# Two attention stages of a decoder written as one loop over sixteen batches

## The chip, the core and the metric

One core of a Trainium2 chip. The time is that of one execution of the whole program on the device, in microseconds; the kernel before took 1897.43 us in the median of three runs (1896.21 to 1898.41).

## What is computed

Two decoder layers over x (16 batches of 112 rows, 256 wide) with a context of 375 rows a batch. Only the first two steps of layer 0 and the head of the third matter here:

```
sim  = x x^T / 16, causal;  A = top 8 of each row
attn = softmax(where(A, q k^T / sqrt(32), -1e9)),   q, k = x Wq^T, x Wk^T
x1   = layernorm(x + gelu((mix x + (1 - mix) attn x) gain + bias) scale)
x2   = layernorm(x1 + softmax((x1 Wq' + bq) (ctx Wk')^T / 16) (ctx Wv' + bv) Wo' + bo)
logits = x2 Wr + br;   xn = layernorm(x2) ln_g + ln_b      (top-1 experts use both)
```

The experts scatter the rows xn to slots sorted by expert. Everything after that is not touched.

## The kernel before, in words

Each stage is a function with a Scope (its tiles and semaphores; leaving it clears the semaphores and sets a barrier of all engines) and one program per engine. Within an engine everything runs in the order written; semaphores tie the engines together.

`similarity_attention` (L96): four rounds (`Fori`), four batches u in each. Each engine does one operation for all four batches, then the next. TensorE (L203): for each batch x x^T (L215) and both projections (L219), then scores (L224), transposes of the probabilities (L227), messages (L230). ScalarE (L232): copies of the projections (L244), exponential (L248), copies (L252), Gelu (L255). VectorE (L257): mask, top 8, adjacency, scores (L277 to L305), the blend with x, gain and bias (L307 to L324), the residual (L327), the layer norm (`layer_norms`, L73: bn_stats, bn_aggr, an addition, the normalisation), with the root on GpSimd (`rstd`, L90). The next round's first matmul waits for the last round's normalised tile (L213). x1 goes to DRAM.

`context_attention` (L336): eleven loads of weights, the products Wq Wk^T and Wv Wo^T (L473 to L485), then again four rounds of four: transposes of x1 (L494), query (L500), scores against the context (L506), row maximum (L584), exponential (L557), transposes (L511) and their copy on VectorE (L587), values (L517), output projection (L523), residual and layer norm (L594 to L601), transposes of x2 (L529), router (L534, L607), second layer norm, gain and bias on GpSimd (L464, L468). x2, logits and xn go to DRAM, 16 stores each. The context is loaded four batches ahead, rows and columns, 375 KB each.

`top1_experts` (L623): loads logits and rows back (L679, L680), fills the scatter's target with zeros (L683), finds places on VectorE (L809 to L854), scatters 16 times on GpSimd (L737) once the zeros are written and the rows there, loads the first rows of slots (L687) and begins its matmuls (L757).

Two lines say how a round holds together:

```
pe.wait_ge(loaded[u], ld)
pe.wait_ge(s["out"], free)     # L213: the tile of the round before is normalised
```

Of the kernel before, what the change touches and what calls it, by code (L numbers as in the profile page):

```python
# [7 lines left out]
ALU = mybir.AluOpType  # L8
# [49 lines left out]

def layer_norm(nc, dve, s, n, x, out, stats, agg, eps=LN_EPS, ln="ln"):  # L60

    nc.vector.bn_stats(stats, x).then_inc(s[ln + "_stats"], 1)
    dve.wait_ge(s["weights"], 16)
    dve.wait_ge(s[ln + "_stats"], n)
    nc.vector.bn_aggr(agg[:, 0:2], stats).then_inc(s[ln + "_aggr"], 1)
    dve.wait_ge(s[ln + "_aggr"], n)
    nc.vector.tensor_scalar(agg[:, 2:3], agg[:, 1:2], eps, None, ALU.add).then_inc(s[ln + "_vare"], 1)
    dve.wait_ge(s[ln + "_rstd"], n)
    return nc.vector.tensor_scalar(out, x, agg[:, 0:1], agg[:, 3:4], ALU.subtract, ALU.mult)  # L70

def layer_norms(nc, dve, s, counts, x, out, stats, agg, done, ln="ln"):  # L73

    units = range(len(counts))
    for u in units:
        nc.vector.bn_stats(stats[:, u, :], x[:, u, :]).then_inc(s[ln + "_stats"], 1)
    for u in units:
        dve.wait_ge(s["weights"], 16)
        dve.wait_ge(s[ln + "_stats"], counts[u])  # L80
        nc.vector.bn_aggr(agg[:, u, 0:2], stats[:, u, :]).then_inc(s[ln + "_aggr"], 1)
# [14 lines left out]
def similarity_attention(nc, ps, a, x1):  # L96

    U = 4
    N = B // U  # L100
    H = 32
    SCORE = float(H) ** -0.5
    x_rows, x_cols = a["x"], a["x_T"].rearrange("(k p) (b s) -> p k b s", p=128, b=B)
    with Scope(nc) as m:
        wqk = m.sb("a_wqk", [128, DK, 2 * H])
        ident = m.sb("a_ident", [S, S])
        causal = m.sb("a_causal", [S, S])
        gain = m.sb("a_gain", [S, D])
        bias = m.sb("a_bias", [S, D])
        logs = m.sb("a_logs", [S, 2])  # L110
        mix = m.sb("a_mix", [S, 9])
        mhalf = m.sb("a_mhalf", [S, 1])
        xa = m.sb("a_x", [S, U, D])
        xt = m.sb("a_xt", [128, U, DK, S])
        qk = m.sb("a_qk", [H, U, 2, S])
        sim = m.sb("a_sim", [S, U, S])
        top = m.sb("a_top", [S, U, 8])
        rep = m.sb("a_rep", [S, U, S])
        new = m.sb("a_new", [S, U, S])
        adj = m.sb("a_adj", [S, U, S])  # L120
        off = m.sb("a_off", [S, U, S])
        sc1 = m.sb("a_sc1", [S, U, S])
        sc2 = m.sb("a_sc2", [S, U, S])
        nmax = m.sb("a_nmax", [S, U])
        prob = m.sb("a_prob", [S, U, S])
        psum_row = m.sb("a_rowsum", [S, U])
        rinv = m.sb("a_rinv", [S, U])
        rmix = m.sb("a_rmix", [S, U])
        probt = m.sb("a_probt", [S, U, S])
        xmix = m.sb("a_xmix", [S, U, D])  # L130
        bl1 = m.sb("a_bl1", [S, U, D])
        bl2 = m.sb("a_bl2", [S, U, D])
        bl3 = m.sb("a_bl3", [S, U, D])
        dlt = m.sb("a_dlt", [S, U, D])
        res = m.sb("a_res", [S, U, D])
        stats = m.sb("a_stats", [S, U, 6])
        agg = m.sb("a_agg", [S, U, 4])
        xo = m.sb("a_xo", [S, U, D])
        s = m.sems("a", "mhalf weights ident0 ident caus0 caus mixa mixb mixc mixd mix sim qk qk_sb masked top rep new adj off score"
                   " sc1 sc2 nmax prob probt probt_sb rinv rmix msg xmix bl1 bl2 bl3 gelu res"  # L140
                   " ln_stats ln_aggr ln_vare ln_rstd out")
        loaded = [m.sem(f"a_loaded{u}") for u in range(U)]
        stored = [m.sem(f"a_stored{u}") for u in range(U)]

        with nc.Block() as block:
            @block.sync
            def _(sp):
                sp.dma_start(wqk[:, :, 0:H], a["L0_attn_W_q_T"].rearrange("(k p) h -> p k h", p=128)).then_inc(s["weights"], 16)
                sp.dma_start(wqk[:, :, H:2 * H], a["L0_attn_W_k_T"].rearrange("(k p) h -> p k h", p=128)).then_inc(s["weights"], 16)
                sp.dma_start(gain[:, :], a["L0_attn_gain"].partition_broadcast(S)).then_inc(s["weights"], 16)  # L150
                sp.dma_start(bias[:, :], a["L0_attn_bias"].partition_broadcast(S)).then_inc(s["weights"], 16)
                sp.dma_start(logs[:, 0:1], a["L0_attn_log_mix"].partition_broadcast(S)).then_inc(s["weights"], 16)
                sp.dma_start(logs[:, 1:2], a["L0_attn_log_scale"].partition_broadcast(S)).then_inc(s["weights"], 16)

                sp.sem_inc(s["out"], U)
                for u in range(U):
                    sp.sem_inc(stored[u], 16)

                def hold(sem, count):

                    sp.wait_ge(s["weights"], 96)
                    sp.wait_ge(sem, count)

                def store(it, done):
                    for u in range(U):
                        hold(s["out"], done[u])
                        sp.dma_start(x1[it * U + u], xo[:, u, :]).then_inc(stored[u], 16)

                for u in range(U):
                    sp.dma_start(xa[:, u, :], x_rows[u]).then_inc(loaded[u], 16)  # L170
                    sp.dma_start(xt[:, u, :, :], x_cols[:, :, u, :]).then_inc(loaded[u], 16)
                with sp.Fori(0, N - 1) as it:
                    n = turns(sp, it, U)
                    for u in range(U):
                        hold(s["qk"], n[u])
                        sp.dma_start(xt[:, u, :, :], x_cols[:, :, it * U + U + u, :]).then_inc(loaded[u], 16)
                    for u in range(U):
                        hold(s["res"], n[u])
                        sp.dma_start(xa[:, u, :], x_rows[it * U + U + u]).then_inc(loaded[u], 16)
                    store(it, turns(sp, it, U, ahead=1))  # L180
                store(N - 1, [N * U + u + 1 for u in range(U)])
                for u in range(U):
                    sp.wait_ge(stored[u], 16 * (N + 1))

            @block.gpsimd
            def _(pool):
                nc.gpsimd.memset(ident[:, :], 0.0).then_inc(s["ident0"], 1)
                nc.gpsimd.memset(causal[:, :], 0.0).then_inc(s["caus0"], 1)
                pool.wait_ge(s["ident0"], 1)
                nc.gpsimd.affine_select(out=ident[:, :], in_=ident[:, :], compare_op=ALU.not_equal, fill=1.0,  # L190
                                        base=0, pattern=[[-1, S]], channel_multiplier=1).then_inc(s["ident"], 1)
                pool.wait_ge(s["caus0"], 1)

                nc.gpsimd.affine_select(out=causal[:, :], in_=causal[:, :], compare_op=ALU.is_gt, fill=NEG,
                                        base=0, pattern=[[-1, S]], channel_multiplier=1).then_inc(s["caus"], 1)
                nc.gpsimd.memset(mhalf[:, :], -0.5).then_inc(s["mhalf"], 1)
                pool.wait_ge(s["mhalf"], 1)
                with pool.Fori(0, N) as it:
                    n = turns(pool, it, U)
                    for u in range(U):  # L200
                        rstd(nc, pool, s, n[u], agg[:, u, :], mhalf[:, :])

            @block.tensor  # L203
            def _(pe):
                pe.wait_ge(s["weights"], 96)
                pe.wait_ge(s["ident"], 1)
                with pe.Fori(0, N) as it:
                    n = turns(pe, it, U)
# [49 lines left out]
            def _(dve):  # L258
# [14 lines left out]
                with dve.Fori(0, N) as it:  # L273
# [54 lines left out]
                    for u in range(U):  # L328
                        dve.wait_ge(s["res"], n[u])
                        if u == 0:  # L330
                            for v in range(U):
                                dve.wait_ge(stored[v], dve.snap(it * 16 + 16))
# [2114 lines left out]
```

## Time and profile before

| | us |
|---|---|
| median of the runs | 1897.43 |
| the profiled execution | 1894.73 |
| its span, first to last instruction | 1893.0 |
| similarity attention | 0 to 116.7 |
| context attention, with its prologue | 119.4 to 293.3 |
| header of the experts, to the first matmul | 296.0 to 338.3 |
| everything after | 338.3 to 1893.0 |

### The profile page before, as it was taken

How to read it: one execution, taken by the hardware profiler on the slowest of the kernel's cores; microseconds unless marked ns; L12 is line 12 of the kernel's file. 1: busy time of each engine (PE TensorE's matmuls, PEld its weight loads, DVE VectorE, ACT ScalarE, POOL GpSimd, SP SyncE). 2: the span in 40 equal slices, each digit the busy share in tenths (PEclk: the TensorE clock that was granted, in tenths of full speed). 3: DMA queues.
4: the chain of work that ended last, by engine and by line, in shares of the span. 5: the costliest groups of instructions: out<-in, count | busy, mean ns of one | idle time of the engine just before them, and what ended most of it. 6: DMA issues, size and time to landing. Idle time of an engine off the chain costs nothing. (4 is left out here: it accounts for less than half of the span.)

```text
span 1893.0 us, 28616 instructions
## 1 busy us (share of the span) xinstructions
PE 1503.7 (79%) x9790; PEld 1089.7 (58%) x9790; DVE 900.6 (48%) x2544; ACT 719.4 (38%) x2169; POOL 582.8 (31%) x590
## 2 busy tenths in 40 slices
PE   4536870899467777548999999999699999999996
PEld 3325760799456555424555555555466677776664
DVE  5643452122158899616777777777513111111242
ACT  2212320122027777714767666766521111221110
POOL 0002224000356777503544444444332400002500
PEclk7667875899767999757999999999889999999998
DMA  2133418799400000037777667767570114440100
GB/s 65 48 97 103 142 59 264 239 341 348 147 13 11 16 14 9 11 104 217 213 201 209 191 193 206 203 201 206 174 218 22 42 48 143 144 138 27 37 14 20
DMA packets 191886, 241.22 MB, mean 127 GB/s; under 512 B 30445, under 2 KB 179033, under 8 KB 191251
## 3 DMA queue, kind: packets, MB, share of 16 engines
q1 hardware_dynamic: 182802, 229.29, 39.7%
q0 software_dynamic: 8960, 10.35, 1.9%
q8 instruction: 70, 1.15, 0.2%
q14 instruction: 54, 0.43, 0.1%
HBM read 172.75 MB, written 69.82 MB: 128 GB/s over the span
## 5 line engine op out<-in xcount | busy, mean ns | idle before, releaser
L1538 POOL TENSOR_TENSOR f_sc<-f_sc,f_mask 112x1500 f32<-112x1500 f32 x64 | 198.9, 3108 | 292.0 <-DVE f_sc L1813 292.0
L1722 ACT ACTIVATE f_sc<-f_sc,f_nmax 112x375 f32<-112x375 f32 x256 | 153.9, 604 | 7.2 <-DVE f_nmax L1821 7.2
L1629 PEld LDWEIGHTS ps<-f_ident,f_sc 112*125 112x125 f32 x768 | 96.0, 192 | 81.9 <-issue 63.5
L2308 DVE TENSOR_TENSOR g_h<-ps,g_sil 128x448 f32<-128x448 f32 x64 | 40.0, 625 | 205.8 <-ACT g_sil L2181 205.7
L1629 PE MATMUL ps<-f_ident,f_sc 112*125 112x112 f32 x768 | 118.7, 292 | 13.8 <-ACT f_pt L1715 7.0
L2181 ACT ACTIVATE g_sil<-ps 128x448 f32<-128x448 f32 x64 | 34.8, 543 | 249.0 <-PE ps L2076 249.0
L1813 DVE TENSOR_TENSOR f_sc<-ps,f_rel_in 112x750 f32<-112x750 f32 x128 | 115.3, 933 | 23.8 <-PE ps L1574 23.7
L1821 DVE CUSTOM_DVE_ANT_0 f_sc<-f_sc,ps 112x375 f32<-112x375 f32 x256 | 122.8, 536 | 0.0
L1715 ACT ACTIVATE f_pt<-ps 125x448 f32<-125x448 f32 x192 | 96.3, 534 | 69.5 <-PE ps L1629 69.2
L2076 PE MATMUL ps<-xt,sg 128*128 128x448 f32 x256 | 108.5, 547 | 0.9 <-ACT g_yd L2197 0.6
L2076 PE MATMUL ps<-xt,su 128*128 128x448 f32 x256 | 107.7, 544 | 0.0
L1593 PE MATMUL ps<-f_pe,f_qr 32*112 32x375 f32 x512 | 90.3, 549 | 17.2 <-DVE f_sc L1813 13.7
L2090 PE MATMUL ps<-sd,g_h 128*128 128x256 f32 x448 | 101.6, 379 | 0.0
L2090 PEld LDWEIGHTS ps<-sd,g_h 128*128 128x128 f32 x448 | 85.3, 190 | 21.0 <-issue 10.9
L1842 DVE COPY f_rel_out<-ps 112x750 f32<-112x750 f32 x64 | 60.1, 940 | 75.0 <-PE ps L1593 75.0
L1203 ACT ACTIVATE d_sc<-d_sc,d_shift 112x112 f32<-112x112 f32 x256 | 95.4, 377 | 0.0
L1574 PE MATMUL ps<-f_kt,f_qc 32*112 32x375 f32 x512 | 86.4, 532 | 9.4 <-DVE f_vm L1869 4.5
L1028 POOL TENSOR_TENSOR d_rel<-d_coef,d_rp 112x448 f32<-112x448 f32 x96 | 88.4, 942 | 6.9 <-DVE d_rp L1369 6.8
L767 PEld LDWEIGHTS ps<-c_xt,c_w 128*128 128x128 f32 x672 | 81.0, 198 | 2.7 <-issue 1.7
L767 PE MATMUL ps<-c_xt,c_w 128*128 128x128 f32 x672 | 81.3, 281 | 1.1 <-ACT c_xt L797 1.1
L2076 PEld LDWEIGHTS ps<-xt,su 128*128 128x128 f32 x256 | 49.3, 193 | 48.4 <-issue 48.4
L2346 DVE TENSOR_TENSOR g_rh<-ps,g_sil 128x282 f32<-128x282 f32 x64 | 28.9, 452 | 100.1 <-ACT g_sil L2213 100.1
(372 smaller groups left out, 3094.6 us busy)
## 6 DMA issues: line engine op xcount, KB each, us to landing
c_w<-in_L_ffn_W SPq DMA_DIRECT2D x42, 1024.0 KB, 6.4
rel<-f_rel_out SPq DMA_DIRECT2D x64, 658.0 KB, 4.3
f_rel_in<-rel SPq DMA_DIRECT2D x64, 656.2 KB, 6.0
g_rg<-in_L_ffn_rg SPq DMA_DIRECT2D x8, 1024.0 KB, 11.4
g_ru<-in_L_ffn_ru SPq DMA_DIRECT2D x8, 1024.0 KB, 12.5
g_rd<-in_L_ffn_rd SPq DMA_DIRECT2D x8, 1024.0 KB, 10.7
b_ct<-in_ctx_T SPq DMA_DIRECT2D x16, 375.0 KB
b_cr<-in_ctx SPq DMA_DIRECT2D x16, 375.0 KB
```

Of the source, the lines that this page charges most:

```text
L767: mm = nc.tensor.matmul(ps[:, bank, col:col + MT], w1[:, u, k, f * 128:(f + 1) * 128], xt[:, u, k, :], start=k == 0, stop=k == DK - 1)
L1028: nc.gpsimd.tensor_tensor(out[:, p, r, :, :].rearrange("p (j e) s -> p j e s", j=2), ordered(coef[:, u, :, k])[:, r, :, :].unsqueeze(3).br ...
L1203: op = nc.scalar.activation(sc[:, b % 2, r, g, :], sc[:, b % 2, r, g, :], ACT.Exp, bias=shift[:, b % 2, 4 * r + g:4 * r + g + 1], accum_ou ...
L1538: nc.gpsimd.tensor_tensor(part, part, mask[:, n % 2, :].unsqueeze(1).broadcast_to([S, 4, C]), ALU.mult).then_inc(s["mul"], 1)
L1593: mm = nc.tensor.matmul(ps[0:S, r, 0:C], qr[rows, b % 2, j, e, :], pe_t[rows, j, :], start=True, stop=True)
L1629: mm = nc.tensor.transpose(ps[0:CP, t, r * S:(r + 1) * S], sc[:, 4 * g + r, c * CP:(c + 1) * CP], ident[:, :])
L1715: nc.scalar.activation(out, src.rearrange("p (k s) -> p k s", s=S), ACT.Copy).then_inc(s["drained"], 1)
L1722: op = nc.scalar.activation(sc[:, h, :], sc[:, h, :], ACT.Exp, bias=nmax[:, h:h + 1], scale=-1.0, accum_out=rsum[:, b % 2, head:head + 1])
L1813: nc.vector.tensor_tensor(sc[:, part, :], ps[0:S, 2 * half:2 * half + 2, 0:C], rel_in[:, g, 2 * half:2 * half + 2, :], ALU.add).then_inc(s ...
L1821: op = nc.vector.tensor_tensor_reduce(sc[:, h, :], sc[:, h, :], ps[0:S, MASK_BANK, 0:C], scale=-1.0, scalar=3.0e38, op0=ALU.add, op1=ALU.m ...
L2076: mm = nc.tensor.matmul(ps[:, u % 2 + bank, 0:HALF], wt[:, k, f * 128:(f + 1) * 128], xt[:, k, cols], start=k == 0, stop=k == DK - 1)
L2090: mm = nc.tensor.matmul(ps[:, 4 + i // 2, i % 2 * D:(i % 2 + 1) * D], h[:, f % 2, i * 128:(i + 1) * 128], sd[:, f, :], start=f == 0 and i ...
```

## The change

`similarity_attention` and `context_attention` go; `fused_attention` takes their place, without loops: n runs from -3 to 15 in Python, and each engine's program has a fixed order in each n for the batches p = n+3, q = n+2, r = n+1, t = n that exist (`live`). The inputs x, x^T and the context are loaded four batches ahead. x1 never leaves SBUF; logits and xn are written to tiles (`lg0`, `xn0`) that an outer Scope holds for the experts. The arithmetic is the same but for its order: gain and bias are applied to x on GpSimd ahead of the message (`xg0`, `xg`), bvo is added to x1 there (`xbias`), and the copy of the transposed probabilities moves from VectorE to ScalarE.

```
 SP   weights of similarity, load_x(0), gain, bias, logs; 4 context weights, load_x(1), 7 small;
      load_x(2), load_x(3), load_ctx(0..3), zero fill of xs (was L683)
+     for n in range(-3, B):
+         if live(n + 2 + U): wait qk, res, xg0 of n + 2;  load_x(n + 2 + U)
+         if live(n + 1 + U): wait pc of n + 1;            load_ctx(n + 1 + U)
+         if live(n + 1):     wait x2 of n + 1;            store x2[n + 1]
 POOL memsets, ident, causal, zero; waits wa, mix, wb
+     n2(v); xg0(p); xrow(v); xg(p); rstd ff(t); rstd a(q); xbias(q); rstd ln(r)      # v = n - 1
 PE
+                for n in range(-3, B):
+                    if live(r):
+                        context_scores(r)
+                    if live(q):
+                        message(q)
+                    if live(p):
+                        similarity(p)
+                    if live(t):
+                        turn_routed(t)
+                    if live(r):
+                        turn_context(r)
+                    if live(p):
+                        score(p)
+                    if p == 0:
+                        combined_weights()
+                    if live(r):
+                        context_values(r)
+                    if live(t):
+                        route(t)
+                    if live(r):
+                        project_out(r)
+                    if live(q):
+                        turn_rows(q)
+                    if live(p):
+                        turn_adjacent(p)
+                    if live(q):
+                        query(q)
 ACT
+     Exp prob(r); Copy qk(p); Copy pt(r); Copy xot(t); Gelu dlt(q); Copy pc(r); Exp aprob(p);
+     [p == 0: Copy wqk, bqk]; Copy xt(q); Copy aprobt(p); Identity qt(q) x2
 DVE
+     cmax(r); bl1(q); bl(q); sim(p); top(p); bn_stats2(t); rep(p); bn_aggr2(t); new(p); add2(t);
+     adj(p); res(q); off(p); moments a(q); sc1(p); sc2(p); amax(p); [p == 0: bvrep, bvo, wvo];
+     normalised x1(q); normalised n1(t); rinv(r); h2(r); moments ln(r); lgall(t); ainv(p); rmix(p);
+     normalised x2(r)
```

The lists of POOL, ACT and DVE give one operation per name, each behind the waits on its inputs; for example

```diff
+                def context_scores(b):
+                    pe.wait_ge(s["q_sb"], b + 1)
+                    pe.wait_ge(got_ct[b % U], 16 * (b // U + 1))
+                    if b:
+                        pe.wait_ge(s["prob"], b)
...
+                    if live(q):
+                        act.wait_ge(s["bl"], q + 1)
+                        nc.scalar.activation(dlt[:, q % 2, :], bl[:, q % 2, :], ACT.Gelu).then_inc(s["gelu"], 1)
...
+                    if live(q):
+                        dve.wait_ge(s["gelu"], q + 1)
+                        nc.vector.scalar_tensor_tensor(res[:, j, :], dlt[:, j, :], mix[:, 7:8], xa[:, q % U, :], ALU.mult, ALU.add).then_inc(s["res"], 1)
...
-                sp.dma_start(lg[:, :, :], logits.rearrange("b s e -> s b e")).then_inc(s["logits"], 16)
-                sp.dma_start(xrow[:, :, :], xn.rearrange("b s d -> s b d")).then_inc(s["rows"], 16)
-
-                sp.wait_ge(s["zero"], 1)
-                sp.dma_start(xs.rearrange("(n p) d -> p n d", p=MT), zero[:, :].unsqueeze(1).broadcast_to([MT, NT, D])).then_inc(s["zeroed"], 16)
...
-                pool.wait_ge(s["zeroed"], 16)
-                pool.wait_ge(s["rows"], 16)
...
-        similarity_attention(nc, ps, a, x1)
-        context_attention(nc, ps, a, x1, x2, xn, logits0)
-        top1_experts(nc, ps, a, logits0, xn, xs0, ys0, slot0, gate0)
+        with Scope(nc) as m:
+            lg0, xn0 = m.sb("lg0", [S, B, E]), m.sb("xn0", [S, B, D])
+            fused_attention(nc, ps, a, x2, xs0, lg0, xn0)
+            top1_experts(nc, ps, a, lg0, xn0, xs0, ys0, slot0, gate0)
```

## Rows read from the trace of the kernel before

**Rows 1.** Busy time by engine (instructions), TensorE's granted clock, DMA; 0 to 293.3 us

```profile
0.00:293.30 293.30, 169.96 (x924) 136.82 (x924) 136.64 (x571) 77.11 (x213) 48.95 (x93) 0.74 0.29 85
```

**Rows 2.** Timeline: start, us, engine, line, operation [idle before], first matmuls of rounds

```profile
34.23 1.09 PE L215 MATMUL ps<-a_xt 128*112 128x112 f32 x4 [9.44 <-DVE a_xo L87]
...
61.48 0.90 PE L215 MATMUL ps<-a_xt 128*112 128x112 f32 x3 [9.43 <-DVE a_xo L87]
...
155.91 5.22 PE L506 MATMUL ps<-b_ct,b_qt 128*112 128x375 f32 x16
...
190.36 5.22 PE L506 MATMUL ps<-b_ct,b_qt 128*112 128x375 f32 x16
```

**Rows 3.** Timeline of TensorE's matmuls, three stages

```profile
38.88 0.65 PE L215 MATMUL ps<-a_xt 128*112 128x112 f32 x4
...
40.33 0.65 PE L215 MATMUL ps<-a_xt 128*112 128x112 f32 x4
...
196.92 0.58 PE L511 MATMUL ps<-b_ident,b_prob 112*125 112x112 f32 x3 [0.36 <-ACT b_prob L557]
...
197.33 5.52 PE L517 MATMUL ps<-b_pt,b_cr 125*128 125x112 f32 x48
...
202.69 3.62 PE L523 MATMUL ps<-b_wvo,b_pc 128*112 128x256 f32 x16
...
655.75 1.74 PE L1105 MATMUL ps<-d_xt,d_wq 128*128 128x112 f32 x8
...
671.58 1.06 PE L1105 MATMUL ps<-d_xt,d_wq 128*128 128x112 f32 x8
```

**Rows 4.** Timeline of ScalarE: the softmax's sum after the scores of rows 2

```profile
192.88 0.20 ACT L557 ACTIVATION_READ_ACCUMULATOR b_prob<-ps,b_nmax 112x1 f32 x1
```

**Rows 5.** Groups by line, 0 to 260 us: busy us, mean ns, idle before

```profile
L327 DVE SCALAR_TENSOR_TENSOR a_res<-a_dlt,a_mix,a_x 112x256 f32<-112x256 f32 x16 | 6.7, 481 | 0.0
...
L548 ACT ACTIVATE b_xt<-ps 128x224 f32<-128x224 f32 x16 | 5.7, 357 | 20.5 <-PE ps L494 20.3
...
L255 ACT ACTIVATE a_dlt<-a_bl 112x256 f32<-112x256 f32 x16 | 5.7, 417 | 16.2 <-DVE a_bl L324 16.2
...
L77 DVE BATCH_NORM_STATS2 a_stats<-a_res 112x6 f32<-112x256 f32 x16 | 5.6, 415 | 0.5
...
L305 DVE TENSOR_REDUCE a_nmax<-a_sc 112x1 f32<-112x112 f32 x16 | 3.2, 267 | 0.0
```

**Rows 6.** Timeline of ScalarE, table loads of similarity attention

```profile
6.63 1.28 ACT L239 ACT_TABLE_LOAD   x1
...
7.93 0.20 ACT L239 ACTIVATE a_mix<-a_mix 112x1 f32<-112x1 f32 x1
...
49.05 1.28 ACT L255 ACT_TABLE_LOAD   x1
```

**Rows 7.** Busy time by engine, 640 to 720 us, in the relation stage

```profile
640.00:720.00 80.00, 56.21 (x628) 46.47 (x627) 73.00 (x193) 59.55 (x240) 57.04 (x76) 0.94 0.05 14
```

**Rows 8.** Timeline of the prologue of context attention

```profile
119.44 0.41 SPq L397 DMA_DIRECT2D b_wq<-in_L_xattn_Wq  x1
...
130.64 2.05 PE L476 MATMUL ps<-b_wk,b_wq 128*128 128x256 f32 x4 [24.00 <-DVE b_bvrep L571]
...
137.62 0.38 ACT L541 ACTIVATE b_wqk<-ps 128x256 f32<-128x256 f32 x1 [27.23 <-PE ps L482]
```

**Rows 9.** Timeline of the expert stage's header

```profile
296.03 0.35 SPq L679 DMA_DIRECT2D c_lg<-logits  x1
...
298.72 0.29 DVE L809 TENSOR_REDUCE c_mx<-c_lg 112x16 f32<-112x128 f32 x1 [12.48 <-DMA c_lg<-logits]
...
308.41 0.17 DVE L847 CAST slot<-c_slotf 112x16 int32<-112x16 f32 x1
...
312.77 1.19 POOL L737 DMA_INDIRECT xs<-c_xrow,slot  x1 [15.34 <-DMA xs<-c_zero]
...
338.30 0.66 PE L757 MATMUL ps<-c_ident,c_xt_rows 128*128 128x128 f32 x2 [36.61 <-DMA c_xt_rows<-xs]
```

More of the change, by code:

```diff
@@ L357, in context_attention @@
         ones = m.sb("b_ones", [128, S])
+        zero = m.sb("b_zero", [MT, D])
         bvrep = m.sb("b_bvrep", [128, DK, S])
@@ L374, in context_attention @@
-        pt = m.sb("b_pt", [CP, U, CC, S])
-        pc = m.sb("b_pc", [128, U, DK, S])
-        h1 = m.sb("b_h1", [S, U, D])
-        h2 = m.sb("b_h2", [S, U, D])
-        stats = m.sb("b_stats", [S, U, 6])
+        qk = m.sb("b_qk", [HA, 2, 2, S])
+        sim = m.sb("b_sim", [S, 2, S])
+        top = m.sb("b_top", [S, 2, 8])
+        rep = m.sb("b_rep", [S, 2, S])
+        new = m.sb("b_new", [S, 2, S])
+        adj = m.sb("b_adj", [S, 2, S])
+        off = m.sb("b_off", [S, 2, S])
+        sc1 = m.sb("b_sc1", [S, 2, S])
@@ L385, in context_attention, with live @@
         n2 = m.sb("b_n2", [S, U, D])
-        n3 = m.sb("b_n3", [S, U, D])
-        lg = m.sb("b_lg", [S, U, E])
-        s = m.sems("b", "weights ident0 ident ones mhalf bvrep pre pre_sb xt xt_sb q q_sb score nmax prob pt pt_sb rinv pc pc_sb"
-                   " o h1 h2 ln_stats ln_aggr ln_vare ln_rstd x2 x2t x2t_sb lgp lg ff_stats ff_aggr ff_vare ff_rstd n1 n2 n3")
-        loaded = [m.sem(f"b_loaded{u}") for u in range(U)]
+        s = m.sems("b", "wa wb zero ident0 ident caus0 caus ones mhalf mixa mixb mixc mixd mix bvrep pre pre_sb sim qk qk_sb masked top rep new adj off"
+                   " score sc1 sc2 amax aprob aprobt aprobt_sb ainv rmix xg0 xg msg bl1 bl gelu res a_stats a_aggr a_vare a_rstd x1 xbias"
+                   " xt xt_sb q q_sb cscore cmax prob pt pt_sb rinv pc pc_sb o h2 ln_stats ln_aggr ln_vare ln_rstd x2"
+                   " x2t x2t_sb lgp lg ff_stats ff_aggr ff_vare ff_rstd n1 n2 n3 zeroed")
+        got_x = [m.sem(f"b_got_x{u}") for u in range(U)]
+        got_ct = [m.sem(f"b_got_ct{u}") for u in range(U)]
+        got_cr = [m.sem(f"b_got_cr{u}") for u in range(U)]
         stored = [m.sem(f"b_stored{u}") for u in range(U)]
+        def live(b):
+            return 0 <= b < B
         with nc.Block() as block:
@@ L441, in _ @@
-                store(N - 1, [N * U + u + 1 for u in range(U)])
-                for u in range(U):
-                    sp.wait_ge(stored[u], 48 * (N + 1))
+                    sp.dma_start(tile[:, :], a[name].partition_broadcast(S)).then_inc(s["wb"], 16)
+                sp.dma_start(wr[:, :, :], a["L0_ffn_Wr"].rearrange("(k p) e -> p k e", p=128)).then_inc(s["wb"], 16)
+                load_x(2)
+                load_x(3)
+                for b in range(U):
+                    load_ctx(b)
+                sp.wait_ge(s["zero"], 1)
@@ new lines, in _, with similarity @@
+                pe.wait_ge(s["wa"], 96)
+                pe.wait_ge(s["ident"], 1)
+                def similarity(b):
+                    u = b % U
+                    pe.wait_ge(got_x[u], 32 * (b // U + 1))
+                    if b:
+                        pe.wait_ge(s["pre_sb"], 6)
+                        pe.wait_ge(s["masked"], b)
+                        pe.wait_ge(s["sc1"], b)
+                    for k in range(DK):
+                        mm = nc.tensor.matmul(ps[0:S, SIM, 0:S], xat[:, u, k, :], xat[:, u, k, :], start=k == 0, stop=k == DK - 1)
+                    mm.then_inc(s["sim"], 1)
+                    for j in range(2):
+                        for k in range(DK):
+                            mm = nc.tensor.matmul(ps[0:HA, QK, j * 128:j * 128 + S], wa[:, k, j * HA:(j + 1) * HA], xat[:, u, k, :], start=k == 0, stop=k == DK - 1)
+                    mm.then_inc(s["qk"], 1)
@@ new lines, in score, with turn_adjacent @@
+                def score(b):
+                    pe.wait_ge(s["qk_sb"], b + 1)
+                    nc.tensor.matmul(ps[0:S, QK, 256:256 + S], qk[:, b % 2, 0, :], qk[:, b % 2, 1, :], start=True, stop=True).then_inc(s["score"], 1)
+                def turn_adjacent(b):
+                    pe.wait_ge(s["aprob"], b + 1)
+                    if b:
+                        pe.wait_ge(s["bl1"], b)
+                    nc.tensor.transpose(ps[0:S, MSG, 0:S], aprob[:, b % 2, :], ident[:, :]).then_inc(s["aprobt"], 1)
@@ new lines, in turn_rows, with query @@
+                def turn_rows(b):
+                    pe.wait_ge(s["x1"], b + 1)
+                    pe.wait_ge(s["pre_sb"], 6)
+                    if b:
+                        pe.wait_ge(s["q_sb"], b)
+                    for k in range(DK):
+                        mm = nc.tensor.transpose(ps[:, XT, k * S:(k + 1) * S], x1[:, b % U, k * 128:(k + 1) * 128], ident[:, :])
+                    mm.then_inc(s["xt"], 1)
+                def query(b):
+                    pe.wait_ge(s["xt_sb"], b + 1)
+                    for j in range(DK):
+                        for k in range(DK):
+                            mm = nc.tensor.matmul(ps[:, XT, 256 + j * S:256 + (j + 1) * S], wqk[:, k, j * 128:(j + 1) * 128], xt[:, b % 2, k, :], start=k == 0, stop=k == DK - 1)
+                    mm.then_inc(s["q"], 1)
@@ new lines, in context_scores, with turn_context @@
+                def context_scores(b):
+                    pe.wait_ge(s["q_sb"], b + 1)
+                    pe.wait_ge(got_ct[b % U], 16 * (b // U + 1))
+                    if b:
+                        pe.wait_ge(s["prob"], b)
+                    for k in range(DK):
+                        mm = nc.tensor.matmul(ps[0:S, CTX, 0:C], qt[:, b % 2, k, :], ct[:, b % U, k, :], start=k == 0, stop=k == DK - 1)
+                    mm.then_inc(s["cscore"], 1)
+                def turn_context(b):
+                    pe.wait_ge(s["prob"], b + 1)
+                    if b:
+                        pe.wait_ge(s["pt_sb"], b)
+                    for c in range(CC):
+                        mm = nc.tensor.transpose(ps[0:CP, PT, c * S:(c + 1) * S], prob[:, b % 2, c * CP:(c + 1) * CP], ident[:, :])
+                    mm.then_inc(s["pt"], 1)
@@ new lines, in context_values @@
+                def context_values(b):
+                    pe.wait_ge(s["pt_sb"], b + 1)
+                    pe.wait_ge(got_cr[b % U], 16 * (b // U + 1))
+                    if b:
+                        pe.wait_ge(s["h2"], b)
+                    for j in range(DK):
+                        for c in range(CC):
+                            mm = nc.tensor.matmul(ps[:, PC, j * S:(j + 1) * S], cr[:, b % U, c, j * 128:(j + 1) * 128], pt[:, b % 2, c, :], start=c == 0, stop=c == CC - 1)
+                    mm.then_inc(s["pc"], 1)
@@ new lines, in project_out, with turn_routed @@
+                def project_out(b):
+                    pe.wait_ge(s["pc_sb"], b + 1)
+                    for k in range(DK):
+                        mm = nc.tensor.matmul(ps[0:S, PC, 256:512], pc[:, b % 2, k, :], wvo[:, k, :], start=k == 0, stop=k == DK - 1)
+                    mm.then_inc(s["o"], 1)
+                def turn_routed(b):
+                    pe.wait_ge(s["x2"], b + 1)
+                    if b:
+                        pe.wait_ge(s["lg"], b)
+                    for k in range(DK):
+                        mm = nc.tensor.transpose(ps[:, ROUTE, k * S:(k + 1) * S], xo[:, b % U, k * 128:(k + 1) * 128], ident[:, :])
+                    mm.then_inc(s["x2t"], 1)
@@ L566, in _ @@
             @block.vector
             def _(dve):
-                dve.wait_ge(s["weights"], 176)
-                dve.wait_ge(s["ones"], 1)
-                for k in range(DK):
-                    nc.vector.tensor_scalar(bvrep[:, k, :], ones[:, :], bv[:, k:k + 1], None, ALU.mult).then_inc(s["bvrep"], 1)
-                dve.wait_ge(s["pre"], 1)
-                nc.vector.tensor_tensor(bvo[:, :], ps[0:S, 6, 0:D], bo[:, :], ALU.add).then_inc(s["bvrep"], 1)
-                for j in range(DK):
-                    nc.vector.tensor_copy(wvo[:, j, :], ps[:, 2 + j, 0:D]).then_inc(s["pre_sb"], 1)
@@ new lines, in _ @@
+                dve.wait_ge(s["mix"], 2)
+                nc.vector.reciprocal(mix[:, 1:2], mix[:, 8:9]).then_inc(s["mix"], 1)
+                dve.wait_ge(s["mix"], 3)
+                nc.vector.tensor_scalar(mix[:, 2:3], mix[:, 1:2], -1.0, 1.0, ALU.mult, ALU.add).then_inc(s["mix"], 1)
+                nc.vector.tensor_scalar(mgain[:, :], gain[:, :], mix[:, 1:2], None, ALU.mult).then_inc(s["mix"], 1)
+                dve.wait_ge(s["mixd"], 1)
+                nc.vector.tensor_tensor(mix[:, 7:8], mix[:, 6:7], mix[:, 5:6], ALU.add).then_inc(s["mix"], 1)
@@ new lines, in _, with moments @@
+                dve.wait_ge(s["mix"], 6)
+                dve.wait_ge(s["caus"], 1)
+                def moments(ln, n, x, stats, agg):
+                    nc.vector.bn_stats(stats, x).then_inc(s[ln + "_stats"], 1)
+                    dve.wait_ge(s[ln + "_stats"], n)
+                    nc.vector.bn_aggr(agg[:, 0:2], stats).then_inc(s[ln + "_aggr"], 1)
+                    dve.wait_ge(s[ln + "_aggr"], n)
+                    nc.vector.tensor_scalar(agg[:, 2:3], agg[:, 1:2], LN_EPS, None, ALU.add).then_inc(s[ln + "_vare"], 1)
@@ L668, in top1_experts @@
         y = m.sb("c_y", [MT, U, D])
-        s = m.sems("c", "logits rows zero zeroed rank thr tno before0 before ones ident0 ident mx eq eqr first oh dif ex se gate cnt"
+        s = m.sems("c", "rank thr tno before0 before ones ident0 ident mx eq eqr first oh dif ex se gate cnt"
                    " cum more tiles start base pos pos2 pos3 slotf slot past whof who scattered xt xt_sb h0 h1 ha hv y y_sb")
@@ L720, in _ @@
             def _(pool):
-                nc.gpsimd.memset(zero[:, :], 0.0).then_inc(s["zero"], 1)
                 nc.gpsimd.memset(ident[:, :], 0.0).then_inc(s["ident0"], 1)
```

701 lines of the change are left out of this document (266 added, 435 removed).

## The prediction, made before the change was built

> **What bounds the kernel now.** I read the page first: the chain that ended last lies in later stages, so it says nothing of this change. Then the busy time of the engines in the stretch that the change rewrites, then the timeline there, then the header of the expert stage. In 293.3 us TensorE is busy 170.0, VectorE 136.6, ScalarE 77.1, GpSimd 49.0, at a granted clock of 0.74 [rows 1]: per batch (16 of them) 10.6, 8.5, 4.8 and 3.1 us, against 18.3 us of time. No engine is the bound; the reader is to see how little of each stretch is shared. The timeline says why: a round of four batches walks through one engine after another. In similarity attention it begins at 34.23 and again at 61.48, 27.25 us, and the first matmul of each has waited 9.4 us for the last normalisation of the round before; in context attention from 155.91 to 190.36, 34.45 us [rows 2]. Together 15.4 us a batch. The rest of the time up to the first expert matmul at 338.30 is two prologues, two barriers, and a header that ends in a scatter [rows 8, 9].
>
> **The change, part by part.** Both attentions become one written-out loop of 19 steps. A full step n does the similarity front of batch p=n+3, its message and normalisation for q=n+2, the context attention of r=n+1 and the routing of t=n. Every engine works through a fixed order, so the length of a step is the longest loop through these orders. I follow it from the context scores of one step to those of the next, TensorE at its high level (2.4 GHz).
>
> 1. TensorE, in order: context scores 1.31 (5.22 for four batches) [rows 2], message 0.45 (two of the records that take 3.62/16), similarity with its projections 1.45 (38.88 to 40.33), two transposes 0.27 (three take 0.41, from 196.92 to the next work) [rows 3]: 3.48. The softmax is hidden here: in the old order its sum is read out by 193.08, 2.72 after the scores began [rows 2, 4].
> 2. Transposes of the probabilities until ScalarE can start, 0.58 [rows 3]. Their copy moves from VectorE to ScalarE: 336 columns, between the 0.36 of 224 columns [rows 5] and the 0.54 that it would be if time went with columns; I take 0.46.
> 3. ScalarE, in order: copy for the router 0.33, then a table load 1.28, then Gelu 0.42 [rows 5, 6]. Before, Gelu came once for four batches; now the exponential and Gelu alternate in every step, which makes two loads a step. A load starts when the instruction ahead ends, not when Gelu's data come (Gelu's load ran at 49.05, with no idle time before it) [rows 6]; here the data are there first, so the whole load lies on the path. After the load of 6.63 ends, at 7.91, the function starts at 7.93, so I add nothing to it. The Trainium skill (ScalarE: Activation LUTs, section "What ACT_TABLE_LOAD costs") puts a drain of 1.38 us behind each load; by that the sum would be 19 us longer, and the start at 7.93 does not agree. The second load, ahead of the similarity's exponential, is covered by VectorE's work of point 4; without that cover it costs 1.28 again.
> 4. VectorE: residual 0.51 with its hand-over, the mask's tensor_scalar 0.20, the moments 0.42 and two small ones at 0.17 (ends 0 and 0.27, the reduction's row) [rows 5]; then three similarity operations of 0.27, in whose time GpSimd takes the root; then the normalisation 0.39 (a 256-column operation of the kind in rows 5). Sum 2.7.
> 5. Turning x1: transposes 0.51 with hand-over, copy 0.36, query 1.06 for eight records at the high level [rows 3, 5], two projections on ScalarE at half a copy's columns, 0.60, and hand-overs 0.2. Sum 2.7.
>
> Step = 3.48 + 0.58 + 0.46 + 2.03 + 2.7 + 2.7 = 11.9 us. Off this path and costed at nothing: context values, output projection and router (TensorE is otherwise idle during points 3 and 4), the second layer norm (VectorE, after the normalisation of x1 while TensorE turns it), and the three 256-column operations moved to GpSimd. If TensorE is slow, the projection delays the turning of x1 and that cover goes. VectorE loses three 256-column operations per batch and the copy, so it needs under 8.5 us of the 11.9; GpSimd gains three, still below half; ScalarE gets about 7.
>
> **Ends for the step.** At the low level (1.2 GHz) the same steps cost up to twice: query 1.74 against 1.06 [rows 3]; scores, message, similarity and transposes doubled. That is 11.9 + 3.5 + 0.3 + 0.3 + 0.7, about 16.7. From below: no copy beyond 0.36, small operations at 0.1, 11.4. I take 12.4, near the high end of the clock: TensorE's 8.2 us of matmuls at that level is 69% of the step, and the relation stage, busy 56.2 of 80 us with short waits, was granted 0.94 [rows 7]; 6% of a step at half speed is about 0.5 us.
>
> **Head, tail, header.** Now the first weights land, the mixing constants are made, and the context weights follow in the same queue. In the old stage those eleven loads took 11.2 us from first issue to first use, and the combined weights 7.0 (130.64 to 137.62) [rows 8]. In the new queue their first issue comes after eight others (0.5 us each), so: 5 + 11.5 + 7.0 + 1.5 for copies = 25 us, when step -2 starts. Step -2 lacks scores, routing, point 2: 11.9 - 1.3 - 0.3 - 1.0 = 9.3. Steps -1 to 12, 14 of them, at 12.4: 173.6. Step 13 has no similarity, so that the softmax's 2.72 sets its point 1: 11. Step 14 is the context chain alone: 2.7 + 1.0, values 1.5 (5.52/4 and a hand-over), copy 0.4, projection 1.1, sum, moments, root and normalisation 2.4, waits 0.3: 9.4. Step 15 is a layer norm and two operations of 256 columns on GpSimd, 3.6. Barrier 1.3, taken within 1 and 3. The expert stage starts at 233.2, before at about 296.
>
> In the header, logits and rows are already in SBUF: VectorE began 2.4 us after the stage did, waiting for the load, and the scatter, ready at 308.58, waited until 312.77 for the zero fill [rows 9]. Both go: 6.5 us. The zero fill (one DMA, and a memset) moves into the attention stage, behind the first four context loads and ahead of the later prefetch in SP's queue; batch 4's rows, queued behind it, are first needed near 60 us, so I cost it at nothing, up to 5 us if it holds them back. SP loses four small transfers a batch. The scatter itself stays: 16 issues on GpSimd, now the whole of the header after the places are known; the first expert matmul follows the first issue by 25.5 us (312.77 to 338.30) [rows 9] and comes at 233.2 + 10.3 + 25.5 = 269.0. Before: 338.3. Gain 69.3; one more barrier, for the outer scope, gives back 0.7. The later stages are the same code.
>
> The profiled execution took 1894.73 us; minus 68.6 gives 1826. The median of the runs is 1897.43, 2.7 longer, so **1829**. A measurement of this kernel tells about 0.2% (3.8 us) from no change.
>
> **Rivals.**
> A. The clock. Five hand-overs a step leave TensorE idle some 0.4 to 1.4 us each, the longest while VectorE makes x1. If the level drops at that gap in every step, query and scores of the next run low: +0.7, +1.3, message +0.45, and at most the similarity's +1.45, so 14.4 to 15.8 a step, 1857 to 1877; in half the steps 1843. For it: in the relation stage it was 0.94 and not 1, and in the whole stretch 0.74 [rows 1, 7], but there with waits of 9 us [rows 2]. Against: at the low level TensorE would be busy nearly all of a step, and the relation stage, at 70%, fell only now and then. The Trainium skill, TensorE: Matmul & The Clock Gate, section "A second HAM failure mode: psum-queue depth-cycling", says that short idle times between groups of matmuls can be enough to make the clock swing; the 0.94 speaks for little of it. Chance 0.2.
> B. A table load costs more than its row: if ScalarE stood still as long again after it, 14 steps × 1.28 = 18, 1847. For it only the rule of point 3; against it the start at 7.93 [rows 6]. Chance 0.05.
> C. Slower. Nothing loops any more, so every instruction of 19 steps is fetched once. If an engine's supply held each step up, it decides from 68.6/14 = 4.9 us a step; at 6 us, 84 - 69 = +15, 1913. Against: the expert stage is already written out, and its first matmuls follow one another. Chance 0.03.
> D. The overlap is not got: an order in one queue that I read as harmless closes a second loop, and a step is as long as the 15.4 of now. Then 3 × 14 = 42 of the gain goes, 1871. Against: I followed each wait in the four orders and found none. Chance 0.07.
>
> The forecast itself, step 11.4 to 13.2, has 0.65. Its own range is 1812 to 1842; the head can be 4 off either way. To hold 8 in 10 it must take in half of A and B: 1808 to 1858. Faster by over 0.2%: forecast, A, B, D, 0.95; within 0.2%: the worst of A, with the low level throughout (16.7: 1829 + 60, and some 7 in head and tail), 0.02; slower 0.03.
>
> **What would show it.** Starts of the context scores 12 to 12.5 us apart; Gelu right after a load of 1.28, VectorE's residual waiting for it; 32 or so loads; granted clock above 0.9 between 35 and 220 us; first combined weight near 17 us; the scatter issued 10 us after the expert stage starts; first expert matmul near 269. A step above 13.5, a low clock, or scores waiting on a DMA would make it wrong.

## The result, and the profile after

The kernel after the change takes 1856.15 us in the median of 4 runs (1854.44 to 1858.7), beside 1897.74 for the kernel before on the same chip: a ratio of 0.977, interval 0.975 to 0.979. The forecast was 1829. The direction holds; of the 68.6 us forecast, 38.6 came between the two profiled executions (spans 1893.0 and 1854.4). The other 30.0 are what the experiments had to find. Lines are those of the kernel after: L331 context scores, L313 turning of x1, L321 query, L358 projection, L431 Gelu.

Busy time by engine over the steps from the first context scores to those of step 13, with the granted clock behind the counts, then over the drain, the steps from there to the expert stage, in which the batches run out (set beside [rows 1]):

```profile
35.40:228.80 193.40, 155.41 (x779) 112.75 (x779) 113.11 (x429) 91.25 (x209) 70.71 (x107) 0.82 0.27 78
...
228.80:259.80 31.00, 19.54 (x76) 13.30 (x76) 11.33 (x36) 7.63 (x17) 8.41 (x14) 0.67 0.04 11
```

14 steps in 193.38 us (scores of 35.40 to those of 228.78, below) are **13.81 us a step**, where the prediction took 12.4. 0.82 was granted, not over 0.9. TensorE's timeline over one step, with what it waited for:

```profile
119.01 2.79 PE L331 MATMUL ps<-b_ct,b_qt 128*112 128x375 f32 x4 [0.69 <-ACT b_qt L454]
121.59 1.05 PE L288 MATMUL ps<-b_xa,b_aprobt 112*112 112x256 f32 x2
...
129.68 0.41 PE L313 MATMUL ps<-b_ident,b_x 112*128 112x112 f32 x2 [1.21 <-DVE b_x L486]
...
130.54 1.15 PE L321 MATMUL ps<-b_xt,b_wqk 128*128 128x112 f32 x8 [0.35 <-ACT b_xt L447]
132.38 2.51 PE L331 MATMUL ps<-b_ct,b_qt 128*112 128x375 f32 x4 [0.69 <-ACT b_qt L454]
...
143.03 0.64 PE L313 MATMUL ps<-b_ident,b_x 112*128 112x112 f32 x2 [1.21 <-DVE b_x L486]
...
144.11 2.05 PE L321 MATMUL ps<-b_xt,b_wqk 128*128 128x112 f32 x8 [0.26 <-ACT b_xt L447]
```

The scores, 5.22 for four batches before [rows 2], so 1.31 each, now take 2.79 and 2.51, the message behind them 1.05. From the next similarity to the query this step runs at the high level: query 1.15, against 1.06 and 1.74 in [rows 3]. Ahead of the scores lie two pauses: 1.21 us while VectorE makes x1, 0.69 while ScalarE makes qt; no other in this step is over 0.35. About one step in three, as at 143.03, is low from the turning of x1 on (query 2.05). The same by stretches, with the clock:

```profile
119.01:121.80 2.79, 2.79 (x5) 1.53 (x6) 0.50 (x1) 0.00 (x0) 2.46 (x4) 0.51 0.42 138
121.80:128.30 6.50, 6.01 (x41) 4.80 (x40) 4.25 (x17) 4.64 (x9) 0.57 (x1) 0.95 0.01 4
128.30:132.38 4.08, 1.82 (x13) 1.30 (x12) 3.37 (x15) 1.89 (x7) 2.27 (x4) 1.00 0.66 167
132.38:134.90 2.52, 2.52 (x5) 1.41 (x6) 0.50 (x1) 0.00 (x0) 2.44 (x4) 0.57 0.45 151
```

0.51 and 0.57 for the scores, 0.95 and 1.00 for the rest: the clock falls to its 1.2 GHz level once a step, behind the pauses (the stretch that holds both, 128.30 to 132.38, still reads 1.00), and is back at 2.4 when similarity begins. That is rival A. Its price here is 2.1 us a step (13.75 from step 0 on, against 11.68 in the first experiment): 1.0 to 1.3 in the scores in every step, the rest in the message and, in some, the query.

ScalarE and VectorE at the table load, and the residual that waits for it (set beside [rows 5, 6]):

```profile
111.26 0.45 ACT L425 ACTIVATE b_pt<-ps 125x336 f32<-125x336 f32 x1 [0.33 <-PE ps L340]
...
111.98 1.28 ACT L431 ACT_TABLE_LOAD   x1
...
113.27 0.42 ACT L431 ACTIVATE b_dlt<-b_bl 112x256 f32<-112x256 f32 x1
...
113.72 0.48 DVE L526 SCALAR_TENSOR_TENSOR b_res<-b_dlt,b_mix,b_xa 112x256 f32<-112x256 f32 x1 [1.72 <-ACT b_dlt L431]
```

The copy of the probabilities takes 0.45 (0.46 taken), Gelu starts where its load ends (111.98 and 1.28, 113.27), and the residual has waited 1.72 for it. The header (set beside [rows 9]):

```profile
259.88 0.29 DVE L758 TENSOR_REDUCE c_mx<-lg 112x16 f32<-112x128 f32 x1 [2.70 <-PEq L35]
...
270.34 1.19 POOL L687 DMA_INDIRECT xs<-xn,slot  x1 [9.30 <-DVE slot L796]
...
289.13 0.93 POOL L687 DMA_INDIRECT xs<-xn,slot  x1 [0.30 <-issue]
294.42 1.29 SPq L640 DMA_DIRECT2D c_xt_rows<-xs  x3
...
297.84 0.66 PE L707 MATMUL ps<-c_ident,c_xt_rows 128*128 128x128 f32 x2 [34.70 <-DMA c_xt_rows<-xs]
```

The first scatter is issued 10.5 us after the stage starts (259.84), the first expert matmul follows 27.5 later (25.5 in [rows 9]). It comes at 297.84, not at 269.0. Of these 28.8 us, the steps are 14 x 1.41 = 19.7, the drain from step 13 to the expert stage 5.8 (31.1 against 25.3; its clock was 0.67), the head 1.1, the header 2.2. Another 1.2 goes behind it, in stages that are the same code.

### The profile page after: what moved, and what is told of

Same layout as the page of the kernel before. It is cut to its first block and busy times, and to the rows that moved or that the text cites. A ratio compares the mean times of both kernels' runs of the same rounds, so it can differ in the third digit from the quotient of the medians.

```text
span 1854.4 us, 27967 instructions
## 1 busy us (share of the span) xinstructions
PE 1525.2 (82%) x9790; PEld 1090.1 (59%) x9790; DVE 899.7 (49%) x2481; ACT 753.9 (41%) x2206; POOL 620.3 (33%) x635
```

## The experiments

Times below are medians, ratios are to the kernel before, timed beside each, and steps are means over the 13 from the scores of step 0 to those of step 13 (the kernel after: 13.75). The code behind the relation stage's first transfer took 1394 to 1407 us in the profiled executions of all these kernels, so small effects are read at the first expert matmul and not at the time.

**Both pauses filled.** Theory: the pauses let the clock fall. Rival: the scores are slow for another reason.

```
+def keep_busy(b, count):
+    pe.wait_ge(s["masked"], min(b + 3, B))
+    for i in range(count):
+        nc.tensor.matmul(ps[0:S, SIM, 256:512], pc[:, b % 2, i % DK, :], wvo[:, i % DK, :], start=True, stop=True)
...
 project_out(r)
+keep_busy(r, 2)
...
 query(q)
+keep_busy(r, 1)
```

> Three matmuls whose result nothing reads are added per step: two behind the projection, while VectorE makes x1, one behind the query, while ScalarE makes qt. Nothing of the outputs changes. Each is half of the projection's 1.12 us at the high clock, 0.56. Clock theory: TensorE is released from its pauses of 1.2 and 0.7 us, the granted clock from 35.4 to 229 us goes from 0.82 to at least 0.95, the scores from 2.84 to 1.31 us, the step from 13.81 to 12.2 to 12.5, the time to 1832 to 1838. Rival, the scores are slow for another reason (reads of PSUM, transfers beside them): scores still 2.5 to 2.8, the time 1856 to 1864.

Measured: 1825.57 us (1823.72 to 1827.94), ratio 0.962 (0.960 to 0.965), step 11.68. The timeline over one step, L381 being the added matmuls, and then engines and clock from 50 to 175 us:

```profile
108.01 1.52 PE L331 MATMUL ps<-b_ct,b_qt 128*112 128x375 f32 x4 [0.26 <-ACT b_qt L463]
...
111.42 0.49 PE L340 MATMUL ps<-b_ident,b_prob 112*125 112x112 f32 x3
...
114.40 0.49 DVE L535 SCALAR_TENSOR_TENSOR b_res<-b_dlt,b_mix,b_xa 112x256 f32<-112x256 f32 x1 [1.71 <-ACT b_dlt L440]
...
115.62 1.03 PE L381 MATMUL ps<-b_wvo,b_pc 128*112 128x256 f32 x4
117.00 0.41 PE L313 MATMUL ps<-b_ident,b_x 112*128 112x112 f32 x2 [0.35 <-DVE b_x L495]
...
118.84 0.60 PE L381 MATMUL ps<-b_wvo,b_pc 128*112 128x256 f32 x2
119.70 1.52 PE L331 MATMUL ps<-b_ct,b_qt 128*112 128x375 f32 x4 [0.26 <-ACT b_qt L463]
```

```profile
50.00:175.00 125.00, 110.04 (x669) 82.85 (x667) 85.94 (x331) 70.25 (x159) 54.55 (x83) 1.00 0.33 96
```

The pauses are 0.35 and 0.26, the scores 1.52, the clock 1.00. Matmuls whose results nobody reads make the kernel some 30 us faster. The time is somewhat below the forecast of 1832 to 1838, because the clock is worth 2.1 us a step and not the 1.4 that I had taken from the forecast's own step; the drain shrinks with it, to 26.1 (201.48 to 227.54).

**One pause filled.** The same with the matmuls behind the projection alone, and then with the one behind the query alone.

```
 project_out(r)
+keep_busy(r, 2)
```

> Only the two idle matmuls behind the projection, in the pause for x1. Clock theory with this pause as the cause: scores mostly at 1.31, step 12.3 to 12.8, time 1835 to 1843. If the pause behind the query counts as much, the step stays above 13 and the time above 1848. Rival without the clock: 1856 to 1862.

```
 query(q)
+keep_busy(r, 1)
```

> Only the one idle matmul behind the query, in the 0.7 us in which ScalarE makes qt. If the pause for x1 is the cause: step 13.5 to 13.9, time 1852 to 1858. If this last pause is what lets the clock fall just ahead of the scores: scores near 1.31, time 1835 to 1843.

Measured: 1830.04 (ratio 0.965, 0.962 to 0.967), step 11.94, and 1834.14 (0.967, 0.964 to 0.970), step 12.42. Both beat their forecasts. With the long pause filled, of the scores of steps 0 to 13 three are slow (2.51, 2.60 and 2.70), with the short one filled eight are above 1.52. From 50 to 175 us, first with x1's pause filled, then with the other:

```profile
50.00:175.00 125.00, 106.01 (x633) 80.46 (x632) 84.02 (x322) 67.77 (x156) 53.67 (x82) 0.97 0.32 93
```

```profile
50.00:175.00 125.00, 103.43 (x584) 76.03 (x583) 80.90 (x310) 65.26 (x150) 53.22 (x81) 0.92 0.32 93
```

The kernel after, the same stretch:

```profile
50.00:175.00 125.00, 100.59 (x507) 72.59 (x508) 73.19 (x279) 58.78 (x135) 46.86 (x71) 0.83 0.29 82
```

So it is not one pause: with only the short one left three of 14 steps are slow, with only the long one left eight, with both all of them (0.97, 0.92 and 0.83). The expectations had set one pause against the other as the cause; neither is it alone.

**The same matmuls where there is no pause.** The rival that is left: not the pauses count but how much TensorE does in all.

```
 turn_routed(t)
+keep_busy(r, 3)          # into bank PT, from r = 2
 turn_context(r)
```

> Three idle matmuls per step as in the run with both pauses filled, but put where TensorE has no pause: between the routing transposes and the transposes of the probabilities. If the pauses let the clock fall, it falls as before: scores 2.5 to 2.84, the step 13.8 plus 0.9 to 2.0 (1.7 us of matmuls at the high level, 0.74 of them hidden, as the probabilities are ready 0.74 before their transposes start), time 1868 to 1884. If only the amount of TensorE's work counts, wherever it lies: scores 1.52, step 11.7 plus 0.9 to 1.2, time 1838 to 1845.

Measured: 1868.65 (1862.44 to 1880.8; ratio 0.981, 0.978 to 0.984), step 15.02. TensorE's timeline around one step (L380 the added matmuls), and the stretch from 50 to 175 us:

```profile
140.62 2.84 PE L331 MATMUL ps<-b_ct,b_qt 128*112 128x375 f32 x4 [0.69 <-ACT b_qt L461]
...
146.88 1.46 PE L380 MATMUL ps<-b_wvo,b_pc 128*112 128x256 f32 x6
...
153.75 0.41 PE L313 MATMUL ps<-b_ident,b_x 112*128 112x112 f32 x2 [1.21 <-DVE b_x L493]
...
156.44 1.52 PE L331 MATMUL ps<-b_ct,b_qt 128*112 128x375 f32 x4 [0.69 <-ACT b_qt L461]
```

```profile
50.00:175.00 125.00, 102.69 (x507) 75.38 (x508) 66.41 (x252) 53.31 (x124) 42.73 (x65) 0.82 0.26 75
```

0.82, and of the scores of steps 0 to 13 all but one at 2.5 to 2.84 (156.44 is that one). TensorE still waits 1.21 us for x1 (153.75). As much added work as in the first experiment, in another place, gives nothing back and costs its own time. That rival falls: the amount of work in a step does not decide. Whether single pauses count or their share of the step is not told apart by these runs.

**Without Gelu.** Both loads of a step go.

```
-nc.scalar.activation(dlt[:, q % 2, :], bl[:, q % 2, :], ACT.Gelu)
+nc.scalar.activation(dlt[:, q % 2, :], bl[:, q % 2, :], ACT.Copy)
```

> Gelu becomes a plain copy, so both table loads of each step go (1.28 us each); the kernel leaves out the Gelu of the similarity attention. The residual no longer waits for the load, so x1 comes 1.3 us earlier in the step and the pause behind the projection almost closes. By the chain alone (scores slow for another reason): step 13.81 less 1.28, 12.5, time about 1838. By the clock theory the pause goes and the clock with it: step 10.9 to 11.5, time 1815 to 1825.

Measured: 1801.23 (1792.46 to 1806.49), ratio 0.949 (0.945 to 0.953), step 10.26, scores 1.52. This kernel leaves out the Gelu. TensorE goes from the projection (112.79, 1.12) to the turning of x1 (113.88) without a pause; the pause of 0.69 behind the query is still there, and the scores behind it are at the high level all the same:

```profile
112.79 1.12 PE L358 MATMUL ps<-b_wvo,b_pc 128*112 128x256 f32 x4
113.88 0.41 PE L313 MATMUL ps<-b_ident,b_x 112*128 112x112 f32 x2
...
116.57 1.52 PE L331 MATMUL ps<-b_ct,b_qt 128*112 128x375 f32 x4 [0.69 <-ACT b_qt L454]
```

Against the step with a high clock, 11.68, that is 1.42 less: the load's 1.28 and little more. So the load lies on the path once, as the prediction's point 3 has it, and it is also what makes the long pause. The step is 0.6 us below the low end of its forecast, 10.9.

**The load under the scores.** If the pause is made by the load, an order that hides the load should close it without added work.

```
 TensorE   +message(q)  context_scores(r)  -message(q)  similarity(p) ...
 VectorE   +bl1(q), bl(q)  cmax(r)  -bl1(q), bl(q)  sim(p) ...
 ScalarE   +Gelu(q)  prob(r)  qk(p)  pt(r)  xot(t)  -Gelu(q)  pc(r) ...
```

> Only order changes, nothing of the computation: TensorE's message goes ahead of the context scores, VectorE's two steps on it ahead of the maximum, ScalarE's Gelu ahead of the context exponential, so that its table load lies under the scores (ScalarE waits 3.5 us there in the kernel after the change). The residual then waits for nothing (1.72 us before), the message fills the 0.7 us in which qt is made, and TensorE has hardly a pause. If the clock falls because of the pauses: scores at 1.31 to 1.52, step 10.2 to 10.8 (with TensorE at some 10 us of work nearly the bound), time 1802 to 1812. If a high clock needed the added matmuls themselves: scores at 2.8, step 11.9 to 12.5, time 1826 to 1836. If the second load of the exponential's table comes into the path: step 11.3 to 11.9, time 1818 to 1828.

Measured: 1814.25 (1812.57 to 1819.76), ratio 0.956 (0.953 to 0.959), step 10.54. The timeline of one step:

```profile
98.55 1.28 ACT L418 ACT_TABLE_LOAD   x1
...
98.59 1.52 PE L331 MATMUL ps<-b_ct,b_qt 128*112 128x375 f32 x4 [0.26 <-ACT b_qt L454]
...
99.93 0.42 ACT L418 ACTIVATE b_dlt<-b_bl 112x256 f32<-112x256 f32 x1
...
100.36 1.28 ACT L421 ACT_TABLE_LOAD   x1
...
102.28 0.48 DVE L526 SCALAR_TENSOR_TENSOR b_res<-b_dlt,b_mix,b_xa 112x256 f32<-112x256 f32 x1
...
106.48 0.36 PE L313 MATMUL ps<-b_ident,b_x 112*128 112x112 f32 x2
...
108.27 0.60 PE L288 MATMUL ps<-b_xa,b_aprobt 112*112 112x256 f32 x2
```

```profile
50.00:175.00 125.00, 106.88 (x670) 80.17 (x668) 93.98 (x365) 75.65 (x177) 65.27 (x96) 1.00 0.33 98
```

Gelu's load (98.55) lies under the scores, the residual (102.28) waits for nothing, the message (108.27) fills the pause behind the query. A pause of 0.65 ahead of the transposes of the probabilities is left (102.37), and the clock stays up. The step is within the forecast; the time is 2 us above it. The drain, in which batches run out and pauses grow, takes 32.3 us (182.88 to 215.13) at a granted 0.59, against 26.1 at 0.96 in the first experiment.

**The same with an added matmul** behind the projection.

```
 project_out(r)
+keep_busy(r, 1)
```

> The same order with one idle matmul (0.56) behind the projection. If TensorE is by now the bound and its clock high without it: the step longer by 0.3 to 0.56, the time 4 to 8 us above that of the order alone. If the order alone leaves the clock low in some steps: the time 3 to 15 us below it.

Measured: 1817.39 (1812.59 to 1817.73), ratio 0.956 (0.953 to 0.959), the same as without it within the interval; the step is 10.89, 0.35 longer. With no pause left at that place, the filler is only work.

**The zero fill back in the expert stage**, its issue and the scatters' wait with it.

```
+sp.dma_start(xs..., zero...).then_inc(s["zeroed"], 16)     # expert stage
+pool.wait_ge(s["zeroed"], 16)                              # ahead of the scatters
```

> The zero fill goes back to the expert stage, the scatters wait for it there. If the scatters set the start of the experts: first scatter at 14.5 to 16.7 us from the stage's start instead of 10.5, first expert matmul at 42 to 44 instead of 38.0, time 1859 to 1862. If the weights' transfers set it: first expert matmul at 37.5 to 39, time 1854 to 1858. The step stays at 13.8 in both.

Measured: 1856.02 (1854.76 to 1862.72), ratio 0.978 (0.975 to 0.982). The header:

```profile
258.84 0.38 SPq L634 DMA_DIRECT2D xs<-c_zero  x1
...
269.45 1.19 POOL L687 DMA_INDIRECT xs<-xn,slot  x1 [9.41 <-DVE slot L796]
...
296.34 0.66 PE L707 MATMUL ps<-c_ident,c_xt_rows 128*128 128x128 f32 x2 [34.73 <-DMA c_xt_rows<-xs]
```

The scatter is issued 11.0 us after the stage's start (258.50) and has last waited for the places, not for the zeros, which were issued at 258.84; the first expert matmul follows the start by 37.8 us, against 38.0. The prediction's reading, that the move itself was worth something, falls: it bought nothing that shows. In the kernel before, the zeros were issued behind the loads of logits and rows, and the scatter waited for them until 312.77 [rows 9]. That these loads were what delayed them is likely, but was not tried by itself.

**The third expert's weights behind the rows.**

```
-for i in range(U): load_up(i); load_down(i)
+for i in range(U - 1): load_up(i); load_down(i)
 sp.wait_ge(s["scattered"], 16 * B)
 for i in range(U): load_rows(i)
+load_up(U - 1); load_down(U - 1)
```

> The third pair of expert weights is loaded behind the expert rows instead of ahead of them. If those weights hold up the last scatters and the rows (4.36 from the last scatter to the rows' load and 3.42 from there to the first expert matmul, against 3.50 and 2.26 in the kernel before): first expert matmul at 35.8 to 36.3 us from the stage's start, time 1853 to 1855. If they don't: 38.0 and 1856. If the third expert then waits for its weights: above 1857.

Measured: 1854.23 (1851.63 to 1860.5), ratio 0.976 (0.973 to 0.979): as a time not told from the kernel after. In the header it can be:

```profile
290.02 0.94 POOL L689 DMA_INDIRECT xs<-xn,slot  x1 [0.30 <-issue]
292.65 1.29 SPq L640 DMA_DIRECT2D c_xt_rows<-xs  x3
...
294.67 0.66 PE L709 MATMUL ps<-c_ident,c_xt_rows 128*128 128x128 f32 x2 [30.70 <-DMA c_xt_rows<-xs]
```

From the last scatter's issue to the rows' load 2.63, against 5.29 (289.13 to 294.42); from there to the first expert matmul 2.02, against 3.42; the matmul 34.0 us after the stage's start (260.67) instead of 38.0. So these weights do hold up scatters and rows, by more than was expected.

**Both together**, the new order and the late weights.

> The new order of message, maximum and Gelu together with the third pair of expert weights behind the expert rows. The step stays at 10.5, the first expert matmul comes 33.8 to 34.2 us after the stage's start instead of 38.1, time 1809 to 1812. If the weights are then waited for later in the stage: 1814.

Measured: 1808.16 (1805.49 to 1815.91, 6 runs), ratio 0.952 (0.949 to 0.954), the fastest of the kernels with the whole computation. First expert matmul 34.1 us after the stage's start (253.05 and 218.96). Against the order alone the intervals of the ratios overlap. The step did not stay at 10.5: it is 10.78, because the clock fell once, in step 0 (0.55 from 51.5 to 60 us), and the next scores were slow:

```profile
59.80 2.84 PE L331 MATMUL ps<-b_ct,b_qt 128*112 128x375 f32 x4
```

Just ahead of the fall TensorE had paused 0.73 us (50.47); with the order alone the same pause (49.70) was followed by no fall. So the new order makes falls rare, but what decides at such a pause stays open.

## Why the prediction was off

The time lies inside the range given for 8 in 10, 1808 to 1858, but at its slow end, and outside the forecast's own, 1812 to 1842. It is inside only because the range had been widened for half of A and B: A's own range began at 1857.

- **Step.** Failed: "I take 12.4, near the high end of the clock". The chain itself was sized well: 11.9 worked out with TensorE high, 11.68 measured once the clock is held. That is not luck of the sum: between the rows of 108.01, 111.42, 114.40, 117.00 and 119.70 of the first experiment lie 3.41, 2.98, 2.60 and 2.70, where point 1, points 2 and 3, point 4 and point 5 have 3.48, 3.07, 2.7 and 2.7. What failed was the clock. I read the relation stage, granted 0.94 [rows 7], as standing for a loop with pauses of 0.4 to 1.4 us; it does not. Its waits were not all short either: one of 2.10 stands just ahead of the slow query of 655.75 (row below the list), and one as long ahead of the fast query of 671.58 [rows 3], so that there a pause was followed by a fall only in some rounds. The 8.2 us of matmuls that went into "69% of the step" were low too: with the order alone, at 1.00, TensorE is busy 106.88 of 125 us, 9.0 of a step of 10.54. Rival A, at 0.2, is what happened; its place (query, scores, message) was right, its price, 2.5 to 3.9 a step, somewhat high, as mostly only the scores run low. The granted clock was 0.51 and 0.57 over the scores and 1.00 ahead of them: one fall in each step. The Trainium skill (TensorE: Matmul & The Clock Gate, section "A second HAM failure mode: psum-queue depth-cycling") says that short idle times between groups of matmuls can make the clock swing; the traces here agree, where I had set the 0.94 against it.
- **Table load.** Right: 1.28 on the path, once a step, and nothing behind it. Rival B does not happen: Gelu at 113.27 begins where the load ends. The drain of 1.38 us that the Trainium skill (ScalarE: Activation LUTs, section "What ACT_TABLE_LOAD costs") adds to each load does not show in these traces, neither behind the load nor ahead of it, where the copy before ends at 111.96.
- **Overlap and supply.** C and D did not happen: with the clock held, the step is the chain's own length.
- **Head.** 35.40 where 34.3 was forecast.
- **Drain.** 25.3 forecast, 31.1 measured, 26.1 with the pauses filled: clock again.
- **Header.** The first scatter 10.5 us after the stage's start, as forecast, but not for both reasons given: with logits and rows in SBUF the zero fill could have stayed where it was. The 25.5 behind it became 27.5. The expert weights were issued from 310.32 on, 2.45 ahead of the first scatter, and now from 271.82, 1.48 behind it, so they reach further into the last scatters and the rows; that this makes the 2.0 is likely, and with the third pair moved the whole header is 34.0.

```profile
654.76 1.15 PE L1105 MATMUL ps<-d_xt,d_wk 128*128 128x112 f32 x8 [2.10 <-ACT d_rt L1226]
```

## What to carry over

When stages are joined so that an engine's waits become short, count the pauses of TensorE that are left, add them per step, and price the matmuls right behind them at the low level until a run shows otherwise. Look first for an order that puts a table load under work that is there anyway: here it shortened the path and closed both pauses at once. When a stall disappears, ask whether it was moved or whether what delayed it has gone.

## What was not expected of the hardware

- TensorE's level fell with pauses of 1.21 and 0.69 us in a step of 13.8 whose other pauses are 0.35 at most; with the first filled the scores were slow in three of 14 steps, with the second in eight, with both filled in none from step 0 on.
- VectorE's normalisation of x2 took 0.73 us (118.78, below) where the same operation for x1 takes 0.40; it runs beside a GpSimd tensor_tensor that starts at 118.64. That this is the cause was not tried.

```profile
115.86 0.40 DVE L486 TENSOR_SCALAR b_x<-b_res,b_agg 112x256 f32<-112x256 f32 x1
...
118.64 0.73 POOL L232 TENSOR_TENSOR b_n<-b_n,b_lng 112x256 f32<-112x256 f32 x1
118.78 0.73 DVE L486 TENSOR_SCALAR b_xo<-b_h,b_agg 112x256 f32<-112x256 f32 x1 [0.40 <-POOL b_agg L57]
```
